# Context keys and values of a cross-attention by seven block products instead of eight

## The diff under test

The context of a batch is handled as two "sides" of 768 and 833 tokens. In each side the product (tokens x 512) x (512 x 512) is cut into 2 x 2 blocks (384 tokens, 256 of the inner dimension, 256 outputs) and computed by seven block products of sums of blocks, in Strassen's manner (Winograd's form), instead of eight. GpSimd makes the sums of the context quarters (4 operations of 128 x 768 for each side) and, once, those of the weight blocks; ACT casts seven parts of a side instead of two groups of four chunks. A key job is now 6 matmuls (128 x 384 or 450), a value job 12 (two token tiles, 256 columns) or 6 (one tile); 65 left-over tokens have jobs of their own. All keys go through `ring[0]`, all values through `ring[1]` (in the first side keys and values each use both). Within a bank the jobs P1, P6, P7, P4 and P5, P3 go on summing on what the one before left there; ACT copies four of seven results out, VectorE adds the other three to what is in SBUF. The rounds of a batch run side by side (four head groups on the one side, then four on the other) instead of alternating, and outputs are folded each round. The first loads of the feed-forward weights are issued when the last projection job is done. The host lays the inputs out accordingly.

```diff
...
+    WB, F0X, XH, F1X = R + 16384, R + 73728, R + 95232, R + 118912
+    PARTS, LONG_W = 7, 452
+    WIDE = 450
+    wb_f = [at(f"wb_f{m}", WB + 14336 * m, [P, PARTS, 2, G]) for m in range(2)]
...
+    QUADRANT = {P2: (0, 0), P1: (0, 0), P6: (0, 1), P7: (1, 1), P4: (1, 0), P5: (1, 1), P3: (0, 1)}
+    OPENS = (P2, P1, P5)
+
+    JOBS = []
+    SLOT = []
+    PLAN = [[[] for _ in range(4)] for _ in range(NR + 1)]
...
+    def interleaved(s, lag, rest):
+
+        keys, values = [(s, "k", u, m) for u in (0, 1) for m in SEGMENTS], value_jobs(s)
+        placed = [(i, 0, job) for i, job in enumerate(keys)]
+        placed += [(lag + i * len(keys) / len(values), 1, job) for i, job in enumerate(values)]
+        placed += [(i + 0.5, 1, job) for i, job in enumerate(rest)]
+        placed.sort(key=lambda x: x[:2])
+        return [x[2] for x in placed if x[0] < len(keys)], [x[2] for x in placed if x[0] >= len(keys)]
...
+    FIRST_JOBS = [(0, "k", u, m) for m in SEGMENTS for u in (0, 1)]
+    JOBS.extend(FIRST_JOBS)
+    SLOT.extend((-2, 0) for _ in FIRST_JOBS)
+    EARLY = range(6)
+
+    def all_slots(rounds):
+        return [(n, q) for n in rounds for q in range(slots_of(n))]
+
+    now, rest = interleaved(1, 2, [])
+    first_values = [(0, "v", "ab"[m % 2], m // 2) for m in range(2 * len(SEGMENTS))]
+    spread(first_values + now, all_slots(range(-1, 3)))
+    for s_ in range(2, NS):
+        now, rest = interleaved(s_, 5 if s_ == NS - 1 else 2, rest)
+        spread(now, all_slots(range(4 * s_ - 5, 4 * s_ - 1)))
+    spread(rest, all_slots((NR - 5,)) + [(NR - 4, 0)])
...
+    def job_bank(k):
+        s, kind, u, m = JOBS[k]
+        if s == 0:
+            return int(u in (1, "b"))
+        return int(kind == "v")
+
+    def job_owner(k):
+        s, kind, u, m = JOBS[k]
+        return "v" if (m == 1 if u == "rest" else m in ADDED) else "a"
...
+    def sp_context(sp, s):
+        for i, j, half in ((P2, 0, 1), (P1, 0, 0), (P7, 1, 0), (P4, 1, 1)):
+            sp.dma_start(x_f[s % 2][i][:, :, :].rearrange("p c t -> p (c t)"), quarter(s, j, half))\
+                .then_inc(sem(f"ctx_loaded{s % 2}"), 16)
...
-                sp.wait_ge(sem("outputs_done"), B)
-                for i, name in enumerate(("g2", "be2")):
-                    sp.dma_start(rows2[:, i, :], row_dram(name)).then_inc(sem("rows2_loaded"), 16)
-
-    def act_split(act, x):
-
-        w = GROUPS[LOADS[x][1]][1]
-        act.wait_ge(sem(f"ctx_loaded{x % 3}"), 16 * (x // 3 + 1))
-        if x == 1:
+        sp_context(sp, 0)
+        sp.wait_ge(sem("normed"), NT)
+        sp.dma_start(wq2[:, :, :], w_dram("wq2")).then_inc(sem("wq2_loaded"), 16)
+        sp.wait_ge(sem("self_proj_done"), 2 * NC + NT)
+        sp_context(sp, 1)
+        sp.wait_ge(sem("self_proj_done"), 2 * NC + NT + NC)
+        for i, name in enumerate(("g2", "be2")):
+            sp.dma_start(rows2[:, i, :], row_dram(name)).then_inc(sem("rows2_loaded"), 16)
+        for s in range(2, NS):
...
+    def act_cast(act, s, i):
+
+        w = width_of(s, i)
+        act.wait_ge(sem("sums_ready"), s + 1)
+        if s == 0:
             act.wait_ge(sem("self_proj_done"), 2 * NC + NT)
-        if x >= 2:
-            act.wait_ge(sem("job_done"), LAST_JOB[x - 2] + 1)
-        act.copy(x_h[x % 2][:, :, 0:w], raw[x % 3][:, :, 0:w]).then_inc(sem("ctx_high"), 1)
-
-    def pool_split(pool, x):
-
-        w = GROUPS[LOADS[x][1]][1]
-        pool.wait_ge(sem("ctx_high"), x + 1)
-        for c in range(NC):
-            pool.tensor_tensor(x_l[x % 3][:, c, 0:w], raw[x % 3][:, c, 0:w], x_h[x % 2][:, c, 0:w].bitcast(F32), ALU.subtract)\
-                .then_inc(sem("ctx_low"), 1)
+        else:
+            act.wait_ge(sem("job_done"), LAST_USE[s - 1][i] + 1)
+        act.copy(x_h[i][:, :, 0:w], x_f[s % 2][i][:, :, 0:w]).then_inc(sem("ctx_high"), 1)
+
+    def pool_sums(pool, link, s):
+
+        f = [x[:, :, 0:W0] for x in x_f[s % 2]]
+        pool.wait_ge(sem(f"ctx_loaded{s % 2}"), 64 * (s // 2 + 1))
+        link(pool.tensor_tensor(f[P5], f[P7], f[P4], ALU.add))
+        link(pool.tensor_tensor(f[P7], f[P1], f[P7], ALU.subtract))
+        link(pool.tensor_tensor(f[P6], f[P5], f[P1], ALU.subtract))
+        if s % 2:
+            for dst, src in ((P5, P1), (P3, P2)):
+                link(pool.tensor_copy(x_f[1][dst][:, :, W0:WIDE], x_f[1][src][:, :, W0:WIDE]))
+        pool.tensor_tensor(f[P3], f[P2], f[P6], ALU.subtract).then_inc(sem("sums_ready"), 1)
+        pool.wait_ge(sem("sums_ready"), s + 1)
+
+    def pool_low(pool, s, i):
+        w = width_of(s, i)
+        pool.wait_ge(sem("ctx_high"), 7 * s + i + 1)
+        pool.tensor_tensor(x_l[s % 2][i][:, :, 0:w], x_f[s % 2][i][:, :, 0:w], x_h[i][:, :, 0:w].bitcast(F32), ALU.subtract)\
+            .then_inc(sem("ctx_low"), 1)
+
+    def pool_weight_sums(pool, link, m):
+
+        f = wb_f[m]
+        pool.wait_ge(sem(f"kv2_loaded{m}"), 64)
+        link(pool.tensor_tensor(f[:, P5], f[:, P7], f[:, P1], ALU.subtract))
+        link(pool.tensor_tensor(f[:, P7], f[:, P3], f[:, P7], ALU.subtract))
+        link(pool.tensor_tensor(f[:, P6], f[:, P3], f[:, P5], ALU.subtract))
+        pool.tensor_tensor(f[:, P4], f[:, P2], f[:, P6], ALU.subtract).then_inc(sem("weight_sums"), 1)
...
+    def high_weights(act, m):
+
+        act.wait_ge(sem("weight_sums"), m + 1)
+        act.copy(wb_h[m][:, :, :, :], wb_f[m][:, :, :, :]).then_inc(sem("split_high"), 1)
+
+    def low_weights(eng, m):
+
+        eng.wait_ge(sem("split_high"), m + 1)
+        eng.tensor_tensor(wb_l[m][:, :, :, :], wb_f[m][:, :, :, :], wb_h[m][:, :, :, :].bitcast(F32), ALU.subtract)\
+            .then_inc(sem("split_low"), 1)
...
+    def pe_bank_copied(pe, k):
+
+        before = BEFORE[k]
+        if before is not None:
+            o = job_owner(before)
+            pe.wait_ge(sem(f"job_copied_{o}"), COUNTS[o][before])
+
+    def three_products(pe, out, i, s, stationary, moving, opens):
+
+        for c in (0, 1):
+            for n, (u, w) in enumerate((("h", "h"), ("h", "l"), ("l", "h"))):
+                m = pe.matmul(out, stationary(u, c), moving(w, c), start=opens and c == 0 and n == 0, stop=c == 1 and n == 2,
+                              skip_group_check=True)
+        return m
 
     def pe_project(pe, k):
 
-        job = JOBS[k]
-        x = job[1]
-        t0, w = GROUPS[LOADS[x][1]]
-        if k >= 2:
-            pe.wait_ge(sem("job_copied_v" if k % 2 else "job_copied_a"), k // 2)
-        pe.wait_ge(sem("ctx_low"), NC * (x + 1))
-        if job[0] == "k":
-            e = job[3] * P
-            for c in range(NC):
-                for n, (wt, xt) in enumerate(((wk_h, x_h[x % 2]), (wk_h, x_l[x % 3]), (wk_l, x_h[x % 2]))):
-                    m = pe.matmul(ring[k % 2][:, 0:w], wt[:, c, e:e + P], xt[:, c, 0:w],
-                                  start=c == 0 and n == 0, stop=c == NC - 1 and n == 2)
+        s, kind, u, m = JOBS[k]
+        out = ring[job_bank(k)]
+        pe_bank_copied(pe, k)
+        pe.wait_ge(sem("ctx_low"), 7 * s + max(operands_of(JOBS[k])) + 1)
+        if kind == "v":
+            pe.wait_ge(sem("split_low"), 2)
+
+        def x_part(i):
+            return {"h": x_h[i], "l": x_l[s % 2][i]}
+
+        def w_part(mat, i):
+            return {"h": wb_h[mat][:, i], "l": wb_l[mat][:, i]}
+
+        if kind == "k":
+            w, x, wt = width_of(s, m), x_part(m), w_part(0, m)
+            last = three_products(pe, out[:, 0:w], m, s, lambda q, c: wt[q][:, c, u * P:(u + 1) * P],
+                                  lambda q, c: x[q][:, c, 0:w], m in OPENS)
+        elif u == "rest":
+            rows = W1 - W0
+            parts = ((P1, 0, True),) if m == 0 else ((P2, 0, False), (P5, G, True), (P3, G, False))
+            for i, col, opens in parts:
+                x, wt = x_part(i), w_part(1, i)
+                last = three_products(pe, out[0:rows, col:col + G], i, s, lambda q, c: x[q][:, c, W0:W1],
+                                      lambda q, c: wt[q][:, c, :], opens)
         else:
-            i, half = job[3], job[4]
-            r, j, t = VTILES[i]
-            cols = slice(0, D) if half is None else slice(half * G, half * G + G)
-            t1 = BASES[r][j] + TILES[r][t][0] - t0
-            rows = tile_width(i)
-            for c in range(NC):
-                for n, (xt, wt) in enumerate(((x_h[x % 2], wv_h), (x_h[x % 2], wv_l), (x_l[x % 3], wv_h))):
-                    m = pe.matmul(ring[k % 2][0:rows, 0:cols.stop - cols.start], xt[:, c, t1:t1 + rows], wt[:, c, cols],
-                                  start=c == 0 and n == 0, stop=c == NC - 1 and n == 2)
-        m.then_inc(sem("job_done"), 1)
+            x, wt = x_part(m), w_part(1, m)
+            for t in ((0, 1) if u == "a" else (2,)):
+                col = (t % 2) * G
+                last = three_products(pe, out[:, col:col + G], m, s, lambda q, c: x[q][:, c, t * P:(t + 1) * P],
+                                      lambda q, c: wt[q][:, c, :], m in OPENS and t != 1)
```

(158 more changed lines are left out.)

454 lines of the change are left out of this document (228 added, 226 removed).

## The program it belongs to

```python
q = jnp.einsum('bsd,hde->bhse', q_in, Wq)
k = jnp.einsum('btd,hde->bhte', k_in, Wk)                       # context: 8 x 1601 x 512
v = jnp.einsum('btd,hde->bhte', v_in, Wv) + bv[None, :, None, :]
scores = jnp.einsum('bhse,bhte->bhst', q, k) * scale
p = jax.nn.softmax(scores, axis=-1)
o = jnp.einsum('bhst,bhte->bhse', p, v)
```

## The kernel as it stood

| | value |
|---|---|
| median time of three runs | 1510.41 us |
| the profiled execution's own time | 1509.29 us |
| its span | 1507.9 us |
| PE busy | 1447.8 us (96%) |
| PEld busy (weight loads) | 1075.4 us (71%) |
| DVE busy | 753.4 us (50%) |
| ACT busy | 567.6 us (38%) |
| POOL busy (GpSimd) | 253.9 us (17%) |
| chain that ended last | PE 87%, DVE 7%, ACT 2%, POOL 2% |
| granted TensorE clock, mean | 0.984 |

### Profiler output for the unedited kernel

The page is one execution under the profiler, slowest core; times in us unless marked ns, Lnnn a source line. Parts: engine busy times, 40 slices in busy tenths (PEclk is TensorE's granted clock), DMA queues, the critical chain, the costliest instruction groups (busy, mean ns, idle before and its releaser), DMA issues.

```text
span 1507.9 us, 30335 instructions
## 1 busy us (share of the span) xinstructions
PE 1447.8 (96%) x13008; PEld 1075.4 (71%) x13008; DVE 753.4 (50%) x1293; ACT 567.6 (38%) x1184; POOL 253.9 (17%) x290
## 2 busy tenths in 40 slices
PE   8799899999999999999999998998989999999998
PEld 7579788887888887878888776786478754444444
DVE  6732332443544545445446457446976544444444
ACT  3323333343434343434344454452433133333332
POOL 1323222211111121111111230502061000000000
PEclk9899999999999999999999999999999999999999
DMA  7013111010101010101011136206000158888881
GB/s 265 2 47 101 44 47 43 22 47 22 47 23 42 26 43 22 47 22 47 23 43 47 43 110 228 78 0 251 1 3 30 47 227 348 347 349 348 348 348 65
DMA packets 48356, 159.99 MB, mean 106 GB/s; under 512 B 4577, under 2 KB 25057, under 8 KB 35937
## 3 DMA queue, kind: packets, MB, share of 16 engines
q1 hardware_dynamic: 48224, 158.06, 28.2%
HBM read 157.00 MB, written 1.05 MB: 105 GB/s over the span
## 4 chain that ended last, share of the span: by engine, by line
PE 87%; DVE 7%; ACT 2%; POOL 2%; issue 1%; DMA 1%; SPq 0%; DVEq 0%; ACTq 0%
PE ring L638 19%; PE ring L648 18%; PE ring L2012 8%; PE turnbank L684 6%; PE pv L2067 6%; PE pv L2012 4%; PE sc L665 4%; PE pv L703 3%; PE sc L1612 3%; PE sc L1180 3%; PE ring L1192 1%; POOL x_l L602 1%; PE sc L2083 1%; PE sc L469 1%; PE sc L394 1%
## 5 line engine op out<-in xcount | busy, mean ns | idle before, releaser
L602 POOL TENSOR_TENSOR x_l<-raw,x_h 128x384 fp32r<-128x384 f32 (+1 forms) x160 | 163.3, 1052 | 690.5 <-ACT x_h L595 690.5
L638 PE MATMUL ring<-x_h,wk_h 128*128 128x384 f32 (+1 forms) x512 | 187.2, 366 | 5.5 <-POOL x_l L602 5.5
L648 PE MATMUL ring<-wv_h,x_h 128*128 128x512 f32 (+2 forms) x520 | 191.5, 368 | 0.0
L792 ACT ACTIVATE prob<-sc,nm 128x384 f32<-128x384 f32 (+1 forms) x256 | 153.8, 611 | 98.4 <-DVE nm L886 56.6
L648 PE MATMUL ring<-wv_h,x_l 128*128 128x512 f32 (+2 forms) x520 | 181.7, 349 | 0.0
L648 PE MATMUL ring<-wv_l,x_h 128*128 128x512 f32 (+2 forms) x520 | 181.2, 348 | 0.0
L881 DVE TENSOR_REDUCE nm<-sc 128x2 f32<-128x898 f32 (+1 forms) x128 | 128.0, 1021 | 102.1 <-PE sc L665 102.1
L638 PE MATMUL ring<-x_h,wk_l 128*128 128x384 f32 (+1 forms) x512 | 177.5, 347 | 0.0
L638 PE MATMUL ring<-x_l,wk_h 128*128 128x384 f32 (+1 forms) x512 | 177.1, 346 | 0.0
L684 PE MATMUL turnbank<-ident,prob 128*128 128x128 f32 x880 | 137.0, 279 | 12.3 <-DVE pT L872 7.0
L872 DVE COPY pT<-turnbank 128x512 f32<-128x512 f32 x126 | 86.7, 688 | 101.2 <-PE turnbank L684 100.8
(11 more groups left out here) (505 smaller groups left out, 2359.7 us busy)
## 6 DMA issues: line engine op xcount, KB each, us to landing
w_raw<-in_ew SPq DMA_DIRECT2D x96, 1024.0 KB, 10.2
raw<-in_ctxT SPq DMA_DIRECT2D x30, 768.0 KB, 4.4
raw<-in_ctxT SPq DMA_DIRECT2D x10, 900.0 KB, 4.7
wf1b<-in_wf SPq DMA_DIRECT2D x1, 2560.0 KB, 10.5
wf2b<-in_wf SPq DMA_DIRECT2D x1, 2560.0 KB, 16.7
wf1a<-in_wf SPq DMA_DIRECT2D x1, 1536.0 KB, 9.5
wf2a<-in_wf SPq DMA_DIRECT2D x1, 1536.0 KB, 12.9
xin<-in_x SPq DMA_DIRECT2D x1, 1024.0 KB, 5.8
```

The source lines that it names most:

```text
L602: pool.tensor_tensor(x_l[x % 3][:, c, 0:w], raw[x % 3][:, c, 0:w], x_h[x % 2][:, c, 0:w].bitcast(F32), ALU.subtract)\
L638: m = pe.matmul(ring[k % 2][:, 0:w], wt[:, c, e:e + P], xt[:, c, 0:w], start=c == 0 and n == 0, stop=c == NC - 1 and n == 2)
L648: m = pe.matmul(ring[k % 2][0:rows, 0:cols.stop - cols.start], xt[:, c, t1:t1 + rows], wt[:, c, cols], start=c == 0 and n == 0, stop=c == ...
L792: act.activation(prob[:, i, 0:WIDTHS[r]], sc[:, i, score_columns(r)], ACT.Exp, bias=nm[:, b % 2, r, h:h + 1], accum_out=psum[:, b % 2, r, ...
```

## Measured

Change in run time: +0.28%.

The kernel did not get faster. The changed one takes 1513.9 us (median, 1510.75 to 1519.12) against 1509.5 us before (1509.16 to 1511.19, eleven runs each); the ratio is 1.0028, with a 95% interval of 1.0016 to 1.0040. It is a small, measurable loss where 38 us of gain were forecast. The profiled execution spans 1513.0 us against 1507.9.

A forecast was written before the change was run, and what follows sets the result against it. The prediction took TensorE to bound the cross-attention: 1510 us, less 57 us of products, plus 19 us (14 us of bank waits, 5 us of weight sums and splits), gave 1472 us, within 1450 to 1500 us.

The forecast's parts named there:

- TensorE bounds the cross-attention, and 57 us of products go: Cross-attention key and value projections: fewer or narrower matmuls save 33 us on keys and 23 us on values, about 57 us.
- GpSimd's and ScalarE's added work otherwise has slack: Added work on GpSimd and ScalarE, apart from the weight sums and wider splits before the first job: no cost.
- 14 us of waits for banks whose copies queue behind softmax work: Projection banks, about 464 jobs: TensorE waits where copies meet exponentials or maxima, 0.03 us a job, 14 us.
- 5 us for the weight sums and splits before the first job: Ahead of the first projection job: weight sums and wider splits may cost 5 us more.
- 70 us of waits for copies behind softmax work: Strongest opposite case: copies queue at most jobs, 0.15 us a job, ending about 1525 us; chance of slower 0.10.

## Looking back

### Why the prediction was wrong

**The main cause.** TensorE saved 51 us of products and lost most of it in waits, 60.4 us instead of 18.5 from its first projection job to the end of the cross-attention. The main cause, by the runs, is that GpSimd's work (sums of context blocks, seven wider splits a side, the split of the value weights: 450 us busy instead of 254) holds VectorE's SBUF-to-SBUF operations until a GpSimd operation ends, and partly delays GpSimd's own part of the norms. Tiny operations of 0.16 us took 1.8 us, one of 0.75 us took 8.14 us, and the copies and transposes behind them made TensorE wait. With all the work done, but GpSimd's context operations in two halves each, the kernel took 1499.6 us, 14 us less: its waits fell by 8 us and its projection matmuls by 6.6. With GpSimd's context operations and its split of the value weights cut to 4 columns, so that block sums and low parts are left out, it took 1475.6 us, 38 us less than changed and 34 us less than before; but that also takes away the 163 us of splits that the kernel before had, so the 38 us are not the price of the added work alone. The Trainium skill, "SBUF — State Buffer", section "Who interferes with whom", states the rule: an operation of VectorE with two SBUF inputs contends with a GpSimd instruction that reads SBUF, and the one that comes second is blocked for the whole of the other. The traces agree, with 1.79 us beside GpSimd's 1.85 and 8.14 beside 7.73, and VectorE's additions from PSUM to the keys kept their 0.56 us for 128 x 384.

The waits cost more than their length. Behind four of seven waits of about 2.2 us for the held copy, TensorE's granted clock was 0.50 (1.2 GHz instead of 2.4) for 3.4 us, with 0.32 us for a step of 384 columns instead of 0.175, and a batch took 102.8 to 102.9 us instead of 101.0 to 101.3. With GpSimd's operations in halves the longest of these waits was 1.4 us and the clock did not fall there. No forecast named this.

**Forecast: TensorE bounds the cross-attention, and 57 us of products go.** The mechanism was right and nearly the size: with the distances of the matmuls' starts added up, 51 us went (599 to 548.5). The clock explains the rest: with GpSimd's operations in halves, where it did not fall in the rounds, they add up to 541.9 us, 57 less than before. 256 columns cost 0.12 to 0.14 us on the mean of a batch, by the operands, not 0.12 throughout.

**Forecast: GpSimd's and ScalarE's added work otherwise has slack.** This is the step that failed. It put a term at nothing and gave no reason; GpSimd was busy 17% of the time. What GpSimd takes from VectorE is not its own time but VectorE's: at least the 14 us that halving its operations gave back, where 0 was forecast. ScalarE had no slack for its casts either: 17.3 us of TensorE's 19.1 us of waits for key copies stood behind two casts each. In the kernel before there were holds too (0.94 us instead of 0.17 in the joining of two halves of a batch), but its steady batches had no wait of TensorE at all.

**Forecast: 14 us of waits for banks whose copies queue behind softmax work.** Waits for banks came and were larger, 19.1 us for key copies alone, but most of what the copies stood behind was not softmax work: it was casts, seven a side instead of two groups, on ScalarE (1.56 us of casts, 1.36 us of waiting, thirteen times like this). The waits for exponentials, of another kind, came to 14.8 us against 4.4 us before. With the copies that empty the banks cut to 32 columns from the third side on the kernel took 1495.5 us, 18 us less; an estimated 5 us of that is granted clock, which fell once in the rounds instead of four times.

**Forecast: 5 us for the weight sums and splits before the first job.** The first projection job did start 4.9 us later (77.33 to 82.19). The loss lay behind it: the query projection started 15.6 us later, and with GpSimd's context work and value weight split cut to 4 columns in that stretch too the kernel took 14 us less than with the context work cut from the third side on alone.

**The risk that was named: 70 us of waits for copies behind softmax work.** The waits of all kinds were 60.4 us, 41.9 more than before, and came for the most part from elsewhere: holds by GpSimd, casts, and exponentials that were late. With 51 us of products saved, 41.9 us of waits, 7 us more in the transposes, outputs and folds, 4.9 us at the start and 2 us behind the last round add up to the 5 us between the two spans.

**What stays open.** Short copies and a light GpSimd were not tried together. How the 38 us divide between holding, GpSimd's own queue and the splits that were there before is shown only in parts: the 14 us that halving brought are holding, with the clock that fell behind it. Casts were never cut alone, so their share of the waits is read from the order in ScalarE's queue. And the same wait of 2.2 us was followed by the lower clock in some batches and not in others; why is not shown.

### What to carry to other kernels

Before giving GpSimd more SBUF-to-SBUF work, look at which VectorE operations with SBUF operands stand ahead of what TensorE waits for, and price each at up to the length of one GpSimd operation, however small it is, and the waits behind it also by the clock that may fall after them. Where the work must stay there, cut it into short operations: in this kernel halves of 1.0 us instead of 1.8 us brought 14 us and made the whole change a gain of 0.7%. A scheme that saves products by adding sums, casts and copies has to be priced by what these put in front of others in their queues; the saving on TensorE, 51 us here, was the easy part.

### What the runs showed of the hardware

A VectorE operation on 128 x 4 numbers, 0.16 us alone, took about as long as the GpSimd `tensor_tensor` that it met (1.79 us beside 1.85); one on 128 x 16, 0.18 us alone, took 2.5 us on the mean beside GpSimd operations of 3.5 us and more. VectorE's additions with a PSUM source were not held (0.54 to 0.56 us in all 64 of 128 x 384). One GpSimd subtraction of 128 x 1536 takes 3.49 us and four of 128 x 384 take 4.04 (1.01 each), so cutting short costs an estimated 0.18 us for each further piece (0.55 over three). With TensorE waiting more ahead of the query projection, its granted clock between 60 and 120 us was 0.73 on the mean instead of 0.88; with GpSimd's operations cut to 4 columns there it is back at 0.88. In the rounds it was 0.50 for 3.4 us after waits of 2.2 us, four times, and for 34 us in all where three of VectorE's operations were moved and the waits reached 3.5 us.
